# Attention output: one copy on ScalarE and an addition from PSUM on VectorE for six pairs of heads

### What is the reference?

```python
x = x + attention4(relu(layernorm(x)), adj)                 # L0: 4 heads of 64
x = x + attention8(relu(layernorm(x)), adj | eye)           # L1: a second layernorm inside, 8 heads of 64
x = x + gated_graph_layer(relu(layernorm(x)), adj)          # L2
x = x + attention4(relu(layernorm(x)), adj)                 # L3
# attention: softmax(where(adj, q @ k.T * 64**-0.5, -max)) @ v, heads joined, @ Wo + bo
# x is (16, 512, 256) in float32, adj (16, 512, 512)
```

### Which lines change?

For pairs 3, 4 and 6 to 9 ScalarE copies only partitions 64 to 127 of the output bank (the LO part), and VectorE adds partitions 0 to 63, read from PSUM, to that copy, one addition of 64x512 for each head, straight into oT_sum. The addition stands at the start of VectorE's slot, ahead of its four masks. TensorE waits for this addition before it writes the bank again. The sum of a pair no longer exists on GpSimd or VectorE for these pairs; GpSimd also makes the sum of pair 1, which was VectorE's. The last head of L3 (at_the_end) loses its HI copies too: VectorE adds from PSUM, in two halves of tokens.

```diff
+    def in_place(h):
+
+        return h // 2 in ((3, 4, 6, 7, 8, 9) if later else ())
...
@@ output_sum
+        if at_the_end(2 * j + 1):
+
+            engine.wait_ge(oT_copied, 2 * j + 1)
+            ops.tensor_tensor(oT_sum[0:HEAD], oT_parts[HI][0:HEAD], oT_parts[LO][0:HEAD], ALU.add)
+            for step, at in enumerate(tokens_of(j)):
+
+                engine.wait_ge(oT_copied, 2 * j + 2 + step)
+                ops.tensor_tensor(oT_sum[HEAD:P, at], oT_bank(2 * j + 1)[0:HEAD, at], oT_parts[LO][HEAD:P, at],
+                                  ALU.add).then_inc(oT_summed, 1 if step else 2)
+            return
...
+    def head_sum(dve, h):
+
+
+        if h % 2 == 0 and h > 0:
+
+            dve.wait_ge(oT_lo, h // 2)
+        own = slice(h % 2 * HEAD, (h % 2 + 1) * HEAD)
+
+        dve.wait_ge(oT_copied, h + 1)
+        nc.vector.tensor_tensor(oT_sum[own], oT_bank(h)[0:HEAD], oT_parts[h % 2][HEAD:P], ALU.add).then_inc(oT_summed, 1)
...
+    def sum_on_pool(done):
+
+        return bool(later) and done + 1 in START[1:-1] and not in_place(2 * done)
...
@@ GpSimd's slot
+            shared = pair_done(s, True)
+            if shared is not None and sum_on_pool(shared):
+                output_sum(pool, nc.gpsimd, shared)
...
-            if done is not None:
+            if done is not None and not in_place(2 * done):
                 output_sum(pool, nc.gpsimd, done)
...
@@ ScalarE's copy_output
             act.wait_ge(oT_done, h + 1)
             own = slice(h % 2 * HEAD, (h % 2 + 1) * HEAD)
+            if in_place(h):
+                nc.scalar.activation(oT_parts[h % 2][HEAD:P], oT_bank(h)[HEAD:P], ACT.Copy).then_inc(oT_copied, 1)
+                return
             for at in tokens_of(h // 2 if h % 2 else None):
-                nc.scalar.activation(oT_parts[HI][own, at], oT_bank(h)[0:HEAD, at], ACT.Copy)
+                if not at_the_end(h):
+                    nc.scalar.activation(oT_parts[HI][own, at], oT_bank(h)[0:HEAD, at], ACT.Copy)
                 nc.scalar.activation(oT_parts[LO][own, at], oT_bank(h)[HEAD:P, at], ACT.Copy).then_inc(oT_copied, 1)
...
@@ VectorE's slot
-            if done is not None:
+            if done is not None and not sum_on_pool(done) and not in_place(2 * done):
                 output_sum(dve, nc.vector, done)
             late = s in LATE_SCORES
+            fresh = head_at(s - 2)
+            if fresh is not None and not in_place(fresh):
+                fresh = None
+            sum_first = fresh is not None
+            if sum_first:
+                head_sum(dve, fresh)
...
@@ TensorE's times_values
+                elif h > 0 and in_place(h - 1):
+
+                    pe.wait_ge(oT_summed, h)
                 elif h > 0:
 
                     pe.wait_ge(oT_copied, h)
```

More of the change, by code:

```diff
@@ L440, in output_sum @@
             engine.wait_ge(oT_lo, j)
+        if at_the_end(2 * j + 1):
[6 more added lines that the diff above has]
+            return
         for step, at in enumerate(tokens_of(j)):
             engine.wait_ge(oT_copied, 2 * j + 2 + step)
-            ops.tensor_tensor(oT_sum[:, at], oT_parts[HI][:, at], oT_parts[LO][:, at], ALU.add).then_inc(oT_summed, 1)
+            ops.tensor_tensor(oT_sum[:, at], oT_parts[HI][:, at], oT_parts[LO][:, at], ALU.add).then_inc(oT_summed, 1 if step else 2)
+    def head_sum(dve, h):
[4 more added lines that the diff above has]
+        nc.vector.tensor_tensor(oT_sum[own], oT_bank(h)[0:HEAD], oT_parts[h % 2][HEAD:P], ALU.add).then_inc(oT_summed, 1)
     def output_lo(engine, ops, j):
@@ L676, in copy_output @@
         def copy_output(h):
-            if h % 2 == 0 and h >= 2:
-                act.wait_ge(oT_summed, h // 2)
+            if in_place(h) and h >= 2 and (h % 2 or in_place(h - 2)):
+                act.wait_ge(oT_summed, h - 1)
+            elif h % 2 == 0 and h >= 2:
+                act.wait_ge(oT_summed, h)
             act.wait_ge(oT_done, h + 1)
             own = slice(h % 2 * HEAD, (h % 2 + 1) * HEAD)
+            if in_place(h):
+                nc.scalar.activation(oT_parts[h % 2][HEAD:P], oT_bank(h)[HEAD:P], ACT.Copy).then_inc(oT_copied, 1)
+                return
             for at in tokens_of(h // 2 if h % 2 else None):
-                nc.scalar.activation(oT_parts[HI][own, at], oT_bank(h)[0:HEAD, at], ACT.Copy)
+                if not at_the_end(h):
+                    nc.scalar.activation(oT_parts[HI][own, at], oT_bank(h)[0:HEAD, at], ACT.Copy)
                 nc.scalar.activation(oT_parts[LO][own, at], oT_bank(h)[HEAD:P, at], ACT.Copy).then_inc(oT_copied, 1)
@@ L691, in output_hi @@
             for step, at in enumerate(tokens_of(j)):
-                act.wait_ge(oT_summed, j + 1 + step)
+                act.wait_ge(oT_summed, 2 * j + 2 + step)
                 nc.scalar.activation(oT[HI][:, j % OT_RING, at], oT_sum[:, at], ACT.Copy).then_inc(oT_hi, 1)
@@ L916, in slot @@
                 done = None
-            if done is not None:
+            if done is not None and not sum_on_pool(done) and not in_place(2 * done):
                 output_sum(dve, nc.vector, done)
             late = s in LATE_SCORES
+            fresh = head_at(s - 2)
[4 more added lines that the diff above has]
+                head_sum(dve, fresh)
             def next_masks():
                 for n in range(4):
+                    if n == 1 and fresh is not None and not sum_first:
+                        head_sum(dve, fresh)
                     if n == 2 and s in H_AT and before:
```

### What does the profiler show before the change?

One profiled execution on the slowest core, in us unless ns is written; L12 is line 12 of the kernel. 1 busy time (PEld: TensorE's weight loads), 2 busy tenths in 40 slices (PEclk: granted clock), 3 DMA queues, 4 the chain that ended last, 5 costly groups with the idle time before them and its releaser, 6 DMA issues. The chain is left out here.

```text
span 514.7 us, 7883 instructions; the slowest of 8 cores (514.3 to 514.7 us)
## 1 busy us (share of the span) xinstructions
PE 477.1 (93%) x2808; PEld 387.5 (75%) x2808; DVE 342.5 (67%) x773; ACT 340.6 (66%) x710; POOL 272.7 (53%) x289
## 2 busy tenths in 40 slices
PE   7979889998889999989999999999999999889895
PEld 6657667877668778767988888888788877667684
DVE  4885698679988885875457455453354465988853
ACT  2797858696799985997364554544435445768972
POOL 2676497543965642567754534426344345556460
PEclk9999999999999999999999999999999999999999
DMA  7201101000000000070150000000000020000011
GB/s 201 46 21 43 41 22 22 0 2 1 1 1 0 2 1 0 2 204 2 41 144 0 1 0 2 0 1 0 1 1 1 0 83 1 9 2 2 3 41 42
DMA packets 12727, 12.70 MB, mean 25 GB/s; under 512 B 1680, under 2 KB 11024, under 8 KB 12688
## 3 DMA queue, kind: packets, MB, share of 16 engines
q1 hardware_dynamic: 12688, 12.20, 9.1%
HBM read 11.14 MB, written 1.05 MB: 24 GB/s over the span
## 5 line engine op out<-in xcount | busy, mean ns | idle before, releaser
L577 POOL TENSOR_SCALAR L_probs<-L_probs,L_row_recip 128x512 f32<-128x512 f32 x128 | 87.7, 700 | 92.0 <-DVE L_row_recip L901 91.5
L701 ACT ACTIVATE L_probs<-L_probs,L_row_shift 128x512 f32<-128x512 f32 x128 | 91.6, 717 | 39.4 <-DVE L_row_shift L892 39.4
L908 DVE TENSOR_TENSOR L_pT<-L_pT_ps,L_pT 128x512 fp32r<-128x512 f32 x120 | 79.2, 684 | 12.0 <-ACT L_pT L716 11.0
L1893 POOL TENSOR_TENSOR L_a<-L_a_full,L_a 128x512 fp32r<-128x512 f32 x32 | 41.6, 1302 | 85.5 <-ACT L_a_full L1928 85.5
L892 DVE CUSTOM_DVE_ANT_0 L_probs<-L_scores_ps,L_mask 128x512 f32<-128x512 f32 x128 | 80.8, 685 | 6.8 <-PE L_scores_ps L1163 6.8
L1195 PE MATMUL L_pT_ps<-ident,L_probs 128*128 128x128 f32 x480 | 68.2, 279 | 15.1 <-DVE L_pT L908 12.6
L1195 PEld LDWEIGHTS L_pT_ps<-ident,L_probs 128*128 128x128 f32 x480 | 52.2, 141 | 34.5 <-DVE L_pT L908 17.0
L1219 PE MATMUL L_oT_ps<-L_pT,L_v_sb 128*128 128x512 f32 x248 | 72.6, 414 | 2.5 <-ACT L_oT_part L685 2.5
L716 ACT ACTIVATE L_pT<-L_pT_ps 128x512 fp32r<-128x512 f32 x120 | 67.5, 596 | 2.3 <-PE L_pT_ps L1195 1.8
L1925 ACT ACTIVATE L_a<-L_a_full 128x512 fp32r<-128x512 f32 x32 | 20.2, 632 | 59.9 <-DVE L_a_full L2000 59.8
L1163 PE MATMUL L_scores_ps<-L_kT,L_qT 64*128 64x512 f32 x384 | 54.1, 410 | 4.3 <-DVE L_row_shift L892 1.4
(11 more groups left out here) (177 smaller groups left out, 861.0 us busy)
## 6 DMA issues: line engine op xcount, KB each, us to landing
L_first_stage<-L_qkv SPq DMA_DIRECT2D x6, 256.0 KB, 4.5
L_later_stage<-L_qkv SPq DMA_DIRECT2D x12, 128.0 KB, 3.2
L_w_stage<-L_W_cols SPq DMA_DIRECT2D x2, 512.0 KB, 7.5
L_attn_stage<-L_attn_t SPq DMA_DIRECT2D x4, 256.0 KB, 5.3
L_mix_stage<-L_A_w_t SPq DMA_DIRECT2D x4, 256.0 KB, 5.9
out<-res SPq DMA_DIRECT2D x4, 256.0 KB, 2.5
res<-x SPq DMA_DIRECT2D x4, 128.0 KB, 3.1
adj_sb<-adj SPq DMA_DIRECT2D x2, 256.0 KB, 7.2
```

The costliest lines, as they stand in the source:

```text
L577: nc.gpsimd.tensor_scalar(part, part, row_recip[:, h % 4, q:q + 1], 1.0, ALU.mult, ALU.mult,).then_inc(probs_ready, 1)
L701: nc.scalar.activation(part, part, ACT.Exp, bias=row_shift[:, h % 4, q:q + 1], scale=-1.0, accum_out=row_sum[:, h % 4, q:q + 1],).then_inc ...
L908: nc.vector.tensor_tensor(pT[LO][:, i % RING], pT_bank(h, t), exact(pT[HI][:, i % RING]), ALU.subtract).then_inc(pT_lo, 1)
L1893: nc.gpsimd.tensor_tensor(a_sb[LO][:, t], a_full[:, t], exact(a_sb[HI][:, t]), ALU.subtract).then_inc(tanh_lo, 1)
```

### What were the times without the change?

| | before |
|---|---|
| median time | 516.58 us |
| the profiled execution's time | 516.45 us |
| its span on the slowest core | 514.7 us |
| PE busy | 477.1 us (93%) |
| DVE busy | 342.5 us (67%) |
| ACT busy | 340.6 us (66%) |
| POOL busy | 272.7 us (53%) |
| slices 11 to 18 of 40, PE | 8 8 9 9 9 9 9 8 |
| the same slices, ACT | 7 9 9 9 8 5 9 9 |
| the same slices, DVE | 9 8 8 8 8 5 8 7 |

### What was expected?

It took a loop between ScalarE and VectorE to bound the six pairs' slots. Terms of +5.4, -0.8 and -0.7 us, with some additions perhaps hidden, were taken as +3.5 us: 520.1 us, 80% range 514.5 to 523.0 us.

### What happened to the run time?

| | before | after |
|---|---|---|
| median time | 516.52 us | 522.23 us (521.86 to 522.89) |
| median span of the eight cores | 514.4 us | 520.15 us |
| ACT busy, slowest core | 340.6 us | 333.3 us |
| DVE busy | 342.5 us | 349.9 us |
| POOL busy | 272.7 us | 268.5 us |

The account below looks back on a forecast made before the run.

Parts of the forecast that it names:

- a loop between ScalarE and VectorE: Slots of the six pairs: ScalarE's exponential waits for VectorE's mask behind two remainders, so an addition ahead adds 0.6 us.
- the 0.40 us that ScalarE sat idle behind its copies: Steady slot before the change: ScalarE already waits 0.40 us, so saving a 0.6 us copy there gains nothing.
- The rival that ScalarE's total load sets the pace: Whole kernel: twelve saved ScalarE copies of 0.59 us come back, about 510 us; no chance of its own given.
- 0.6 us for a slot: VectorE's addition ahead of the first mask: about 0.60 us at the pace of back-to-back remainders, added in full.
- about nine slots that pay for the addition in full: Of the twelve heads, about nine have a steady slot that grows by 0.6 us: +5.4 us.
- Head 16's addition was to cost nothing: One slot of the twelve, where VectorE waits for TensorE anyway: the addition there costs nothing.
- slots around the normalisation that might hide the addition: Some slots around the normalisation may hide the addition, so the total was taken as +3.5 us.
- the two slots where VectorE's own sum of a pair fell away: Two slots where the addition replaces VectorE's 0.69 us sum and its 0.38 us wait: -0.8 us together.
- The end of the kernel: Two 64x256 copies of 376 ns leave ScalarE's last chain at the kernel's end: about -0.7 us.
- The rival that every addition would also hold back the next output product: All twelve slots lose 1.0 us as VectorE frees the bank late: about 528 us; slower by over 2%, chance 0.03.

### Why was the prediction right, and where it was too small?

The forecast was a small loss, 520.1 us within 514.5 to 523.0, and the kernel took 522.23 us, 5.7 us more than the 516.52 us of before where 3.5 were foreseen.

**The main cause.** The prediction said that a slot of L1 is paced by a loop between ScalarE and VectorE: ScalarE's last two copies of transposed probabilities, VectorE's two remainders of them, VectorE's first mask, ScalarE's first exponential; and that the addition ahead of the mask would lengthen this loop by its whole time. That held: the main cause of the loss is that the addition stands ahead of the mask for which ScalarE's exponential waits. The changed kernel goes from the remainders' start to the exponential in 2.77 us instead of 1.93 us. With the additions taken out and the rest of the change kept, the kernel took 516.0 us, 0.7 us less than before, so the twelve additions cost 6.4 us. With each addition moved behind the slot's first mask and nothing else altered the kernel took 517.7 us, 0.9 us above the kernel before: of the 6.4 us some 4.8 (5.7 - 0.9) came from where the addition stood. The other 1.6 us stay behind the mask as well. There TensorE's output product waits for its bank in six of the twelve slots, 0.19 to 0.67 us each, as the trace shows; that this wait alone makes the 1.6 us was not tried.

**ScalarE's saved copies were worth nothing in the changed kernel.** The prediction argued it from the 0.40 us that ScalarE sat idle behind its copies. A run that gave ScalarE a copy of 0.63 us back for each of the twelve heads took 522.04 us, the time of the changed kernel; the copy lay in the wait, now 1.70 us, ahead of the exponential. The rival that ScalarE's total load sets the pace, with 510 us, is gone with it. Nor does VectorE's load alone set it: behind the mask the same additions, with VectorE as busy (348.9 us against 349.9), cost a quarter.

**The term that was too small: 0.6 us for a slot.** The prediction took the addition at 0.60 us, the pace of remainders that follow one another: 0.68 us each, less an overlap of 0.08 us. Eight slots grew by 0.82 to 0.87 us. For both heads of a pair the addition reads its second operand, ScalarE's copy, from partition 64, between instructions that start at partition 0, and nothing overlaps it on either side: it starts 0.03 us behind the end of the remainder and the mask 0.03 us behind its own end, so each side loses 0.11 us. With the addition over the same 64 partitions but all operands from partition 0 the kernel took 519.3 us, and with one over all 128 partitions 519.7 us (the sums of these two kernels are not the reference's); these eight slots then grew by 0.56 to 0.62 us, the size that was forecast. The jump of the start partition is worth 2.6 to 2.9 us of the 5.7, and what is left without it, 2.6 to 2.9 us by the ratios, is near the 3.5 that was foreseen. The Trainium skill's page VectorE: DVE Perf Modes, section Two Vector instructions with no wait between them, says that an instruction starts only when all earlier Vector instructions have finished if one of its inputs starts in another group of 32 partitions than the last input read from that memory, or its output in another than the last output into it. The traces agree with it, for the addition and for the mask behind it: each starts 0.03 us behind the end of the instruction ahead. Only starts at 0 and at 64 were tried.

**The count of slots.** The prediction counted about nine slots that pay for the addition in full. They were eight, with 0.55 us for the first head of L1's second graph (head 16) and 0.24 us for the one behind it. Head 16's addition was to cost nothing, as VectorE waits 2.19 us for TensorE ahead of it. It cost 0.55 us, since the addition stands in VectorE's order behind the instruction that waits, not ahead of it; only the 0.20 us that the mask itself had waited for its scores hid part of it. The prediction also took 0.4 us off for slots around the normalisation that might hide the addition. The slot whose addition follows the normalisation's statistics directly hid nothing: it grew by 0.84 us.

**The small gains.** For the two slots where VectorE's own sum of a pair fell away 0.4 us each was foreseen; 0.23 us came. With the operands from partition 0 it was 0.48 us, so the start at partition 64 took the difference here too. The end of the kernel was to give 0.7 us and gave 0.62 us. Behind pair 4, where the additions stop, 0.26 us were given back, and 0.17 us behind pair 9 (0.07 to 0.75 us by core, so hardly clear of noise); no step of the prediction had either. Added up, 6.7 us for the eight slots and 0.8 us for heads 16 and 17, less 0.5, 0.4 and 0.6 us for these gains and 0.1 us around pair 1 and the start, make 5.9 us, beside 5.7 us by the times. The rival that every addition would also hold back the next output product and cost 1.0 us in all twelve slots, for 528 us, did not come: in the changed kernel's trace TensorE's waits for the sums ahead of that product come to 0.9 us in all, in three of the twelve slots.

### What carries over to other kernels?

When work moves from one engine to another, place it by the chain, not by the load: find the instruction that the other engine waits for next, and put the new work behind it. Here the same additions cost 6.4 us ahead of the first mask and about 1.6 us behind it, while the work they saved lay in a wait and was worth nothing. Idle time of an in-order engine helps only the instructions that stand ahead of the one it waits with, and on VectorE an operand that starts at another partition than its neighbours' should be costed without the overlap of back-to-back instructions. The same reading shows where time could be gained: with no such additions, and VectorE's sums of pairs 1, 3 and 7 moved from the start of its slot to GpSimd, the kernel took 514.7 us, 2.2 us less than the kernel before (0.7 us of it from pair 1 and the new end of L3).

### What did the runs show of the hardware?

On VectorE the addition over 64 partitions took as long as the one over 128 (0.67 to 0.68 us each for 512 columns). With all operands starting at partition 0, it overlapped the instruction ahead by 0.08 to 0.09 us in eleven of twelve slots, and the mask behind it overlapped it by 0.07 to 0.09 us in all, at either height. With an operand at partition 64 the addition started 0.03 us behind the end of its predecessor in all twelve slots of the changed kernel, on every core (30 to 33 ns), and the mask behind it did the same: 0.23 us for an addition between neighbours that start at partition 0. Splitting the sum of a pair into two additions on VectorE so that each works on half of the partitions doubles its time, as each took 0.68 us where the whole sum took 0.69 us.
